# Layer 0's later extra rounds: the select ahead of the preceding fold, with a buffer of its own

## The diff under test

A buffer `sel_y` is added. The test for a second round now stands ahead of the first fold. Within the loop VectorE waits for the preceding gather, makes the select of the next round into `sel_y`, and then does the preceding round's fold; the last round's fold stands behind the loop. TensorE's gather of a later round reads `sel_y` and waits for the select and, in a wait of its own, for the preceding fold, which frees `ps_x`.

```diff
+        sel_y = sb0("sel_y", [P, CHUNK], BF16)
...
                     with pe.Fori(1, rounds):
                         nth = pe.snap(laters, min_val=1, max_val=MAX_SLOTS)
+                        kept = pe.snap(slots, min_val=1, max_val=MAX_SLOTS)
                         pe.wait_ge(x_sel, nth)
+                        pe.wait_ge(x_maxed, kept)
                         carry(pe)
-                        gather(ps_x[:, :], g * BLOCKS + k, sel_x[:, k, :]).then_inc(x_gathered, 1)
+                        gather(ps_x[:, :], g * BLOCKS + k, sel_y[:, :]).then_inc(x_gathered, 1)
...
                     base = dve.snap(slots, min_val=1, max_val=MAX_SLOTS)
-                    keep_extra(base, b)
                     with dve.If(rounds > 1):
                         with dve.Fori(1, rounds) as e:
-                            dve.tensor_scalar(sel_x[:, q, :], code[:, slot, q, :],
+                            dve.wait_ge(x_gathered, base + e - 1)
+                            carry(dve)
+                            dve.tensor_scalar(sel_y[:, :], code[:, slot, q, :],
                                               cap_k[:, bass.ds(e + PICKS, 1)], code_k[:, bass.ds(e + PICKS, 1)],
                                               ALU.min, ALU.is_equal).then_inc(x_sel, 1)
-                            keep_extra(base + e, b)
+                            keep_extra(base + e - 1, b)
+                    keep_extra(base + rounds - 1, b)
                     dve.reg_add(slots, slots, rounds)
```

## What the kernel has to compute

```python
vals = jnp.max(jnp.where(mrows[:, :, None], X[None, :, :], neg), axis=1)
has_nbr = jnp.any(mrows, axis=1)
out = jnp.where(has_nbr[:, None], vals, 0.0)       # layer 0, by chunks of rows
x = _layernorm(x + out)
x = _layernorm(x + layer1(x, W, a, adj))           # attention over the same adj
```

## Baseline

| what | value |
|---|---|
| time, median of 3 runs | 7085.51 us (7084.53 to 7097.02) |
| the profiled execution, its own time | 7090.82 us |
| its span in the trace | 7089.1 us |
| granted TensorE clock, mean | 0.941 |
| busy: PE, DVE, ACT | 5840.8, 6175.2, 4921.4 us |
| first extra selects, L905 | 254, 347 ns each |
| later extra selects, L922 | 67, 413 ns each |
| extra folds, L911 | 321, 686 ns each |
| chain that ended last, DVEq L920 | 1% |

### Profiler output for the unedited kernel

The page is one execution under the profiler, slowest core; times in us unless marked ns, Lnnn a source line. Parts: engine busy times, 40 slices in busy tenths (PEclk is TensorE's granted clock), DMA queues, the critical chain, the costliest instruction groups (busy, mean ns, idle before and its releaser), DMA issues.

```text
span 7089.1 us, 124937 instructions
## 1 busy us (share of the span) xinstructions
PE 5840.8 (82%) x34583; PEld 3506.3 (49%) x34583; DVE 6175.2 (87%) x7121; ACT 4921.4 (69%) x7980; POOL 5.8 (0%) x34
## 2 busy tenths in 40 slices
PE   4998989989889989999999899964776777777676
PEld 2444434444444444444444344433766667667666
DVE  7988989888889888989999888856899998999987
ACT  6776757766667667767777676634777777777775
POOL 0000000000000000000000000000000000000000
PEclk9999999999999999999999999977888998888998
DMA  3333323333333333333333333312222122221221
GB/s 104 97 96 90 96 76 93 93 87 90 90 88 96 90 88 96 98 91 93 92 97 94 84 93 90 89 39 75 62 62 62 59 62 62 62 62 59 62 62 59
DMA packets 311457, 574.55 MB, mean 81 GB/s; under 512 B 35346, under 2 KB 169190, under 8 KB 310518
## 3 DMA queue, kind: packets, MB, share of 16 engines
q1 hardware_dynamic: 301988, 561.01, 28.4%
q10 hardware_dynamic: 8658, 4.23, 0.3%
HBM read 422.60 MB, written 141.43 MB: 80 GB/s over the span
## 4 chain that ended last, share of the span: by engine, by line
PE 50%; DVE 26%; issue 16%; ACT 5%; DVEq 3%; ACTq 0%; DMA 0%; SPq 0%
PE ps L665 38%; DVE best L894 8%; DVE wts L1053 4%; PE ps L805 3%; DVE wts L1088 3%; DVE best L911 3%; PE ps L657 2%; PE ps L648 2%; DVE wts L1058 2%; PE ps L797 2%; ACT pen L562 2%; ACT wts L556 2%; DVEq L920 1%; DVE wts L1063 1%; DVE best L902 1%
## 5 line engine op out<-in xcount | busy, mean ns | idle before, releaser
L665 PE MATMUL ps<-sel_all,parts 128*128 128x512 bf16 x15600 | 3786.9, 382 | 203.0 <-DVE best L894 178.4
L894 DVE TENSOR_TENSOR best<-best,ps 128x1024 f32<-128x1024 f32 x2048 | 2481.2, 1216 | 174.0 <-PE ps L665 128.6
L665 PEld LDWEIGHTS ps<-sel_all,parts 128*128 128x128 bf16 x15600 | 1464.8, 99 | 1890.9 <-DVE best L894 337.8
L437 ACT ACTIVATE code<-ps 128x512 bf16<-128x512 f32 x1050 | 623.8, 594 | 1243.3 <-PE ps L657 1114.0
L797 PE MATMUL ps<-identf,wts 128*128 128x128 f32 x4096 | 592.9, 296 | 674.3 <-DVE wts L1088 673.1
L805 PE MATMUL ps<-hid,wT 128*128 128x128 f32 x8192 | 1060.7, 288 | 1.8 <-ACT wT L576 1.0
L805 PEld LDWEIGHTS ps<-hid,wT 128*128 128x128 f32 x8192 | 1028.2, 205 | 6.3 <-ACT wT L576 5.9
L797 PEld LDWEIGHTS ps<-identf,wts 128*128 128x128 f32 x4096 | 504.9, 153 | 715.4 <-DVE wts L1088 608.8
L883 DVE TENSOR_SCALAR sel_all<-code,cap_k 128x2560 bf16<-128x2560 bf16 x833 | 734.3, 882 | 142.3 <-DVE best L911 100.4
L576 ACT ACTIVATE wT<-ps 128x1024 f32<-128x1024 f32 x512 | 520.6, 1018 | 324.2 <-PE ps L805 283.5
L438 ACT ACTIVATE sel_all<-ps,edge 128x512 bf16<-128x512 f32 x1050 | 713.4, 679 | 0.0
(11 more groups left out here) (134 smaller groups left out, 2814.6 us busy)
## 6 DMA issues: line engine op xcount, KB each, us to landing
adj_i<-in_adj SPq DMA_DIRECT2D x848, 317.5 KB, 3.3
pen_scratch<-pen_o SPq DMA_DIRECT2D x844, 158.8 KB, 3.3
pen<-pen_scratch SPq DMA_DIRECT2D x256, 512.0 KB, 3.8
m_x<-in_x SPq DMA_DIRECT2D x16, 256.0 KB, 2.7
dcol<-d_scratch SPq DMA_DIRECT2D x1, 4096.0 KB, 12.2
out_x<-x_all SPq DMA_DIRECT2D x4, 1024.0 KB, 7.5
x_all<-in_x ACTq DMA_DIRECT2D x13, 280.0 KB, 3.9
counts<-code SPq DMA_DIRECT2D x209, 5.0 KB
```

The source lines that it names most:

```text
L665: last = pe.matmul(dst, parts[:, part, blk, :], picked, start=(part == 0), stop=(part == 2))
L894: dve.tensor_tensor(acc, acc, got, ALU.max).then_inc(pair_kept[p], 1)
```

## Timing with the edit

The kernel now needs 2.1% less time.

| what | before | after |
|---|---|---|
| time, median of 6 runs each | 7093.92 us | 6943.72 us (6940.56 to 6946.81) |
| ratio, 95% interval | | 0.9788 (0.9778 to 0.9798) |
| span of the profiled execution | 7089.1 us | 6938.8 us |
| granted TensorE clock, mean | 0.941 | 0.943 |
| last operation of layer 0 starts at | 4651.82 us | 4504.75 us |

The kernel is 150 us faster. Layer 0 ends 147 us earlier in the trace, so the gain was made there.

A forecast was written before the change was run, and what follows sets the result against it. The prediction took VectorE's pauses around the extra folds, which TensorE waits on in layer 0, to lie on the path setting the end. Terms of 76 us and 40 us made about 115 us less: 6972 us, range 6925 to 7040.

The forecast's parts named there:

- Where the change acts: Layer 0: TensorE's idle time ends on VectorE, 162 us on the pair's fold and 112 us on a later round's select.
- The test behind each extra fold: Slots with one extra round: register instructions and fetch behind the fold pause VectorE 0.40 us, 254 x 0.40 = 102 us.
- three quarters: Share of the 102 us pause in slots with one extra round taken to reach the end: 76 us.
- a fetch: Behind the branch of the round-count test: counted with two register instructions in the pause of about 0.40 us.
- That the test is free ahead of the fold: Ahead of the extra fold, the test runs under the pair's fold of 1.2 us, which VectorE still has in hand.
- the way to the other side: VectorE's queue: test, two more waits, larger body cost 0.2 us net per 254 slots, about 7135 us; slower by over 0.2%: 0.05.
- The later rounds: 67 later rounds: select before fold removes the pause between them, 67 x 0.6 = 40 us, nearly all TensorE's wait.

## Review

### Why the forecast held, and which term was too small

The kernel became 150 us faster (7093.92 to 6943.72 us, ratio 0.9788). The main cause is that VectorE's test for a second extra round moved from behind the extra fold to ahead of it. With that alone, the order in the loop and the buffer as before, the kernel took 6967.24 us, 129.5 us less than its own runs of the kernel before (7096.73 us). The select ahead of the fold, with TensorE's new wait, brought the last 23.5 us; the buffer brought nothing (6944.27 us with the old one).

The forecast was 6972 us, in a range of 6925 to 7040; the measured 6943.72 us lies in it, 28 us below the likeliest case. In the gain the miss is larger: the forecast took about 115 us off 7085.51 us, and over six runs the kernel before took 7093.92 us and the gain was 150 us.

- Where the change acts. The forecast said that TensorE's idle time ends on VectorE, so VectorE's pauses around the extra fold are on the path. That was right. TensorE's idle time ahead of its gathers (L665, now L666), in the groups of instructions of the whole execution, before (L894 is the fold of the pair, L922 the select of a later round):

```profile
L665 PE MATMUL ps<-sel_all,parts 128*128 128x512 bf16 x15600 | 3786.9, 382 | 203.0 <-DVE best L894 178.4 <-DVE best L891 24.0
...
L665 PE MATMUL ps<-sel_x,parts 128*128 128x512 bf16 x963 | 271.1, 391 | 136.2 <-DVE sel_x L922 129.6 <-issue 5.9 <-DVE sel_x L905 0.5
```

after (L897 is the fold of the pair, L914 the extra fold):

```profile
L666 PE MATMUL ps<-sel_all,parts 128*128 128x512 bf16 x15136 | 3688.9, 382 | 150.7 <-DVE best L897 100.9 <-DVE best L894 25.6
...
L666 PE MATMUL ps<-sel_y,parts 128*128 128x512 bf16 x198 | 57.5, 400 | 76.3 <-DVE best L914 76.3
```

and in the kernel that has the change and works the number out again behind the fold:

```profile
L666 PE MATMUL ps<-sel_all,parts 128*128 128x512 bf16 x15136 | 3691.6, 382 | 225.5 <-DVE best L897 180.1 <-DVE best L894 21.4 <-DVE sel_all L886 0.2
...
L666 PE MATMUL ps<-sel_y,parts 128*128 128x512 bf16 x198 | 59.7, 413 | 76.6 <-DVE best L914 76.6
```

  The wait on the pair's fold goes from 178.4 to 100.9 us and, with the test behind the fold again, back to 180.1; the wait ahead of a later round goes from 129.6 to 76 us and stays there. (The counts of matmuls differ because some records are missing; the waits are what is read here.) Together the two waits fall by 131 us.

  The other 19 us fit a term that the forecast did not have, TensorE's clock. Where later rounds follow each other, the same three matmuls took longer (start us, us, instruction, wait ahead of it), before:

```profile
1012.80 0.81 PE L665 MATMUL ps<-sel_x,parts 128*128 128x512 bf16 x3
...
1028.52 1.44 PE L665 MATMUL ps<-sel_x,parts 128*128 128x512 bf16 x3 [1.82 <-DVE sel_x L922]
```

  Between 1028 and 1034 us the granted clock was 0.50, the lower of its two levels (1.2 GHz, not 2.4), in a row of five gathers that each waited for a select, the first for 2.12 us and the others for 1.8 us. By the record of the granted clock, TensorE stood at this level for 140 us of layer 0 before and for 96 us after. From 100 us to the end of layer 0 its busy time was 4151.5 us before (21744 matmuls, mean granted clock 0.98) and 4132.4 us in the changed kernel with the old buffer (21746 matmuls, 0.99), which takes the time of the kernel after and whose trace has as many records as that of the kernel before: 19 us less. With the test moved alone, where the wait ahead of a later round lies between (107.0 us in all), the lower level was held for 116 us. No run varied the clock by itself, so that shorter waits kept it up fits these traces but is not shown.

- The test behind each extra fold. The forecast charged 254 x 0.40 = 102 us of pause and let three quarters, 76 us, reach the end. Putting count and branch back behind the last fold of each slot cost 78 us. In the full timelines this lengthened the pauses behind the last folds by 99.5 us in all, where the change had shortened them by 105.5 us, so both the pause and the share of it came out close. The three quarters were a choice that no row fixed, so that the share fits to a few per cent is partly luck. Why about a quarter of the pause does not reach the end was not tried; with the branch alone put back, some 0.7 of the pause reached the end as well. The forecast called the 0.14 us behind the branch's record a fetch; the profile shows nothing there, and no run tells what it is.

- That the test is free ahead of the fold. The forecast said that it would run under the pair's fold of 1.2 us, and named as the way to the other side that the queue would pay more than it hides (7135 us). It did not. The Trainium skill, "Advanced Engine Details and Errata", section "Sequencer and Instruction Queues", says that the sequencer puts an engine's instructions into a queue, where they wait for their semaphores, and runs control instructions itself. The trace agrees: in a slot without a later round the register work and the branch ran from 727.41 to 727.70, under the fold ahead of the pair's (727.13 to 727.81) and before the pair's fold began at 727.72. In a slot with a later round it began at 736.61 behind the start of the pair's fold, and the select still came without a pause at 737.65, before that fold's end at 737.73. The last register record of that select ended at 737.30, so some 0.7 us of the fold's 1.22 us were used.

- The later rounds: this is the term that was too small. The forecast took 67 x 0.6 = 40 us, the pause between fold and select. The pause itself was sized rightly (42.7 us in 67 times before, none after), but what TensorE waited less was more. TensorE's wait ahead of a later round fell from 1.93 us (129.6 / 67) to 1.14 us (76.3 / 67), which is 0.79 us each, 53 us in all. The chain of waits of the kernel before shows what a pause alone leaves out (L911 is the extra fold, L920 the test, L922 the later select):

```profile
751.85 1.23 DVE best L894
753.08 0.02 issue
753.11 0.70 DVE best L911
753.80 0.03 issue
...
753.92 0.16 DVEq L920
...
754.43 0.42 DVE sel_x L922
754.85 0.14 issue
754.99 0.38 PE ps L665
```

  The test stood in this pause too. With the test moved alone the wait was 107.0 us, 1.60 us each: of the 0.79 us, 0.34 us came with the place of the test and 0.46 us with the order. From the end of the pair's fold (L894) to the gather were 1.91 us. In the slot of the kernel after they are 1.03 us (737.73 to 738.76): the pause of 0.63 us is gone, and about 0.25 us more, since select and fold, with no wait between them, each start 0.08 or 0.09 us before the one ahead ends, where each started 0.02 us or more behind it, and the gather follows the fold by 0.09 us instead of the select by 0.14. The forecast added the durations of the operations as if each began when the last had ended. With the test behind the last folds again, 72 us of the gain remain; 53 us of them are this wait, and the other 19 us have the size of TensorE's shorter busy time above.

### What to carry to other kernels

Here a test on a run-time value cost no pause where the engine still had an instruction in hand, and about 0.4 us of pause behind an instruction whose semaphore the program had just waited for: put the count and the branch ahead of such a wait, also on the path where the branch does nothing. Before paying for a new order or a new buffer, see what the same instructions bring in the old one: here the place of the test was worth 129.5 us, the order with its new wait 23.5 us and the buffer nothing. When a change takes a wait from between two operations of one engine, read the gain from the chain's end points, as the overlap of the two comes on top of the pause.

### What the runs showed of the hardware

A branch cost more here than its record. Over the body in a slot without a second round it has a record of 0.06 us and 0.14 us of nothing behind it (731.80 to 732.00); in the slot with a second round, where the body is entered, 0.05 us and 0.03 us (754.12 to 754.20 in the chain of the kernel before):

```profile
754.12 0.05 DVEq L920
754.17 0.03 issue
754.20 0.04 DVEq L921
```

The branch alone behind 254 folds lengthened the pause by 0.19 us each and the kernel by 35 us. The Trainium skill, "Advanced Engine Details and Errata", section "Control Flow Timing", gives about 108 ns for a compare-and-branch; the measured 0.08 us where the body is entered and 0.20 us where it is jumped over lie on both sides of it, and the measured ones decide. Each of the two figures of the chain is read in one slot. The register operation that works out the number (0.16 us, and 0.04 us behind it) took the chain about as long as the jump did.

TensorE ran three matmuls of a gather in 0.81 us at the higher clock and in 1.44 us at the lower, and in layer 0 of the kernel before it did so behind waits of 1.8 us that came one after the other.
